# Tail of a recurrent attention block with a top-k feed-forward: output sums, variances, deviations and output projection in another form

### What is the reference?

```python
def step(St, inp):                       # one token, 16 heads
    kt, qt, vt, at, bt = inp
    err = jnp.einsum('bhij,bhj->bhi', St, kt) - vt
    Sn = at[..., None] * St - (bt[..., None] * err)[..., None] * kt[:, :, None, :]
    return Sn, jnp.einsum('bhij,bhj->bhi', Sn, qt)
...
var = out.var(-1, keepdims=True)
o = (out - mu) * jax.lax.rsqrt(var + 1e-05) * ln_g + ln_b
o = (o * sigmoid(x @ Wg.T)).reshape(Bb, Ss, H * DV)
attn = o @ Wo.T
...
x = layernorm(x + attn)
z = x @ ternary_quant(W_syn).T + b_syn
thresh = top_k(z, 102)[0][:, -1:]
hidden = where(z >= thresh, relu(z), 0.0)
x = layernorm(layernorm(x + hidden @ ternary_quant(W_out).T + b_out, gamma, beta))
```

### What does the change do?

The last chunk's blocks of leaves 3 to 6 are formed two at a time in the last two leaves, and only leaf 7 is left after the last step. The last chunk's result is summed in two parts, leaves 0 to 6 and leaf 7. Variances are matmuls with 32 columns of ones as weights, in four column tiles, so that a chunk's variances stand in rows of 128 values; their roots and reciprocals work on 128x128 tiles of a chunk, and a matmul with a selecting matrix (`pick`) spreads them. The output projection is done for each chunk as its gating ends: head h goes to column tile h % 4, ScalarE copies the four partial sums, and a matmul with four stacked 32x32 identities (`fold`) adds them. The filler matmuls before and after the projection are gone. The bias matmuls of the W_syn product stand ahead of the wait for its input, and its two halves are signalled one by one.

```diff
@@ -670,6 +670,16 @@
...
                 ps[:, bank, P * i:P * i + P].rearrange("p (g r h) -> p g h r", g=GROUPS, h=HG))
+    def late_at(r):
+        return H * sum(width[LATE:r])
+    def ahead_at(c, l):
+        if c + 1 < CHUNKS:
+            return (l - 3,) if l >= 3 else ()
+        return {3: (0,), 4: (1,), 5: (2,), 6: (3, 4), 7: (5, 6)}.get(l, ())
@@ -978,8 +986,7 @@
...
             if has_out(c):
-                if 3 <= l < LEAVES:
-                    r = l - 3
+                for r in ahead_at(c, l):
                     if r < 2:
@@ -1018,10 +1025,11 @@
...
                 norms["centre"](pe, l - 3)
-            if last and l >= 6:
-                if l == 6:
-                    pe.wait_ge(sig["pb_ev"], OUT_CHUNKS - 1)
-                norms["variances"](pe, l - 6)
+            if last and l == 6:
+                norms["variances"](pe, 0)
+                norms["variances"](pe, 1)
+            if last and l == 7:
+                norms["variances"](pe, 2)
             if l == LEAVES - 1 and not last:
@@ -1093,8 +1101,7 @@
...
         pe.wait_ge(sig["u"], STEPS)
-        pe.wait_ge(sig["pqadd"], LEAVES * (OUT_CHUNKS - 1) + LATE)
-        out_rest(CHUNKS - 1)
+        ahead_out(CHUNKS - 1, LEAVES - 1, B6, 0)
@@ -1221,6 +1228,8 @@
...
                     norms["squares"](act, l - 4)
+                if last and l == LEAVES - 1:
+                    norms["roots"](act, 0, 2)
                 if has_out(c) and l == 6:
@@ -1308,7 +1317,7 @@
...
             o = c - FIRST_OUT
-            dve.wait_ge(sig["dpq"], LEAVES * o + (r + 1 if r < LATE else LEAVES))
+            dve.wait_ge(sig["dpq"], LEAVES * o + (r + 1 if r < LATE or c + 1 == CHUNKS else LEAVES))
             part = flat(pq[:, :, LEAF * r:])
@@ -1335,20 +1344,26 @@
...
+        def summed(c, lo, hi):
+            o = c - FIRST_OUT
+            t = slice(LEAF * lo, LEAF * hi)
+            add(pq[:, :, t, :], pq[:, :, t, :], pb[:, :, t, :]).then_inc(sig["psum"], 1)
+            dve.wait_ge(sig["psum"], o + (1 if lo == 0 else 2))
+            for q in range(GROUPS):
+                ins = nc.vector.scalar_tensor_tensor(
+                    out=oa[:, o, HG * q:HG * q + HG, t].rearrange("p h t -> p t h"), in0=pq[:, q, t], scalar=1.0 / SCALE,
+                    in1=cio[:, q, LEAVES * o + lo:LEAVES * o + hi].rearrange("p l t h -> p (l t) h"), op0=ALU.mult, op1=ALU.mult)
+            return ins
         def late(c, r):
...
             o = c - FIRST_OUT
-            outputs(c, r, B6, H * sum(width[LATE:r]))
+            outputs(c, r, B6, late_at(r))
             if r == LEAVES - 1:
...
                 dve.wait_ge(sig["pb"], o + 1)
-                add(pq[:, :, :, :], pq[:, :, :, :], pb[:, :, :, :]).then_inc(sig["psum"], 1)
-                dve.wait_ge(sig["psum"], o + 1)
-                for q in range(GROUPS):
-                    ins = nc.vector.scalar_tensor_tensor(
-                        out=oa[:, o, HG * q:HG * q + HG, :].rearrange("p h t -> p t h"), in0=pq[:, q], scalar=1.0 / SCALE,
-                        in1=cio[:, q, LEAVES * o:LEAVES * o + LEAVES].rearrange("p l t h -> p (l t) h"), op0=ALU.mult, op1=ALU.mult)
-                ins.then_inc(sig["out"], 1)
+                summed(c, 0, LEAVES).then_inc(sig["out"], 1)
@@ -1400,12 +1415,19 @@
...
                     late(c - 1, l + LATE)
-                if has_out(c) and l >= 3:
-                    outputs(c, l - 3, DP[(l - 3) % 2], 0)
+                if m + 1 == STEPS:
+                    norms["inverse"](dve, 0)
+                if has_out(c):
+                    for r in ahead_at(c, l):
+                        outputs(c, r, DP[r % 2], 0)
             if c + 1 < CHUNKS:
                 boundary(c)
-        for r in range(LATE, LEAVES):
-            late(CHUNKS - 1, r)
+        dve.wait_ge(sig["pqadd"], LEAVES * (OUT_CHUNKS - 1) + LEAVES - 1)
+        dve.wait_ge(sig["pb"], OUT_CHUNKS)
+        summed(CHUNKS - 1, 0, LEAVES - 1)
+        outputs(CHUNKS - 1, LEAVES - 1, B6, 0)
+        dve.wait_ge(sig["pqadd"], LEAVES * (OUT_CHUNKS - 1) + LEAVES)
+        summed(CHUNKS - 1, LEAVES - 1, LEAVES).then_inc(sig["out"], 1)
@@ -1549,6 +1571,7 @@
...
     wo, xo, gam = sb("wo", [P, H, HID]), sb("xo", [P, HID]), sb("gam", [P, HID])
+    pick, fold = sb("pick", [P, BLOCKS, P]), sb("fold", [P, CHUNK])
@@ -1559,6 +1582,7 @@
...
     stats, mv, dev, rd = (sb(n, [P, 3, k]) for n, k in (("stats", 6), ("mv", 2), ("dev", 1), ("rd", 1)))
+    part = sb("part", [P, OUT_CHUNKS, HID])
@@ -1592,18 +1615,13 @@
...
-    def variances(pe, chunks):
-        for c in chunks:
-            for b in range(BLOCKS):
-                i = BLOCKS * c + b
-                mm = nc.tensor.matmul(ps[:, VAR if c == EARLY else EARLY_VAR, i:i + 1], squares(c)[:, P * b:P * b + P], ones[:, 0:1], start=True, stop=True)
+    def variances(pe, c):
+        pe.wait_ge(sig["sq"], c + 1)
+        pe.wait_ge(sig["gained"], max(c + 1, 2))
+        for b in range(BLOCKS):
+            mm = nc.tensor.matmul(ps[CHUNK * b:CHUNK * b + CHUNK, VAR[c], P * c:P * c + P], ones[:, 0:CHUNK], squares(c)[:, P * b:P * b + P], start=True, stop=True)
         mm.then_inc(sig["var_mm"], 1)
-    def early_variances(pe, c):
-        pe.wait_ge(sig["sq"], max(c + 1, 2))
-        pe.wait_ge(sig["gained"], max(c + 1, 2))
-        variances(pe, [c])
@@ -1611,25 +1629,22 @@
...
         act.wait_ge(sig["cent_mm"], c + 1)
+        if c == 0:
+            nc.scalar.activation(tried[:, :], eps, ACT.Sqrt)
         nc.scalar.activation(squares(c), ps[:, CENTRED[c], :], ACT.Square).then_inc(sig["sq"], 1)
...
-    norms.update(variances=early_variances, centre=centre, read=centred_read, squares=squared)
-    def root_first(act):
-        act.wait_ge(sig["var_mm"], EARLY)
-        nc.scalar.activation(rs[:, 0:EARLY * BLOCKS], ps[:, EARLY_VAR, 0:EARLY * BLOCKS], ACT.Sqrt, scale=1.0 / P, bias=eps).then_inc(sig["sd"], 1)
-    def inverted(dve, n, cols):
-        dve.wait_ge(sig["sd"], n + 1)
-        nc.vector.reciprocal(rs[:, cols], rs[:, cols]).then_inc(sig["step"], 1)
-        dve.wait_ge(sig["step"], n + 1)
-    def diagonal(dve, c):
-        nc.vector.tensor_tensor(squares(c).rearrange("p (b i) -> p b i", i=P), ident[:, :].unsqueeze(1).broadcast_to([P, BLOCKS, P]),
-                                     rs[:, BLOCKS * c:BLOCKS * c + BLOCKS].unsqueeze(2).broadcast_to([P, BLOCKS, P]), ALU.mult).then_inc(sig["diag"], 1)
+    def roots(act, lo, hi):
+        act.wait_ge(sig["var_mm"], hi)
+        nc.scalar.activation(rs[:, lo:hi, :], ps[:, VAR[lo], P * lo:P * hi].rearrange("p (c n) -> p c n", n=P), ACT.Sqrt, scale=1.0 / P, bias=eps).then_inc(sig["sd"], hi - lo)
+    def inverse(dve, c):
+        dve.wait_ge(sig["sd"], c + 1)
+        nc.vector.reciprocal(rs[:, c, :], rs[:, c, :]).then_inc(sig["inv"], 1)
+    norms.update(variances=variances, centre=centre, read=centred_read, squares=squared, roots=roots, inverse=inverse)
@@ -1644,46 +1659,62 @@
...
+            pe.wait_ge(sig["inv"], c + 1)
             for b in range(BLOCKS):
-                mm = nc.tensor.matmul(ps[:, SCALES[c], P * b:P * b + P], ones, squares(c)[:, P * b:P * b + P], start=True, stop=True)
+                mm = nc.tensor.matmul(ps[:, SCALES[c], P * b:P * b + P], pick[:, b, :], rs[:, c, :], start=True, stop=True)
             mm.then_inc(sig["rs_mm"], 1)
-        def keep_busy(n, bank=SPARE):
+        def heads(c):
+            pe.wait_ge(sig["gated"], c + 1)
+            for h in range(H):
+                i = h % HG
+                mm = nc.tensor.matmul(ps[CHUNK * i:CHUNK * i + CHUNK, HEADS[c], 0:HID], og[:, h, CHUNK * c:CHUNK * c + CHUNK], wo[:, h, :],
+                                      start=(h < HG), stop=(h >= H - HG))
+            mm.then_inc(sig["part_mm"], 1)
+        def folded(c):
+            pe.wait_ge(sig["part_ev"], c + 1)
+            return nc.tensor.matmul(ps[CHUNK * c:CHUNK * c + CHUNK, ATTN, 0:HID], fold[:, :], part[:, c, :], start=True, stop=True)
+        def keep_busy(n, bank):
...
         values_free(pe)
-        early_variances(pe, EARLY - 1)
+        pe.wait_ge(sig["loaded"], NL)
+        scales(0)
         start(pe)
         centre(pe, EARLY)
-        pe.wait_ge(sig["diag"], 1)
-        scales(0)
-        pe.wait_ge(sig["sq"], EARLY + 1)
-        variances(pe, [EARLY])
-        for c in range(1, EARLY + 1):
-            pe.wait_ge(sig["diag"], c + 1)
-            scales(c)
-        pe.wait_ge(sig["loaded"], NL)
-        pe.wait_ge(sig["gained"], EARLY)
-        keep_busy(5)
-        pe.wait_ge(sig["gated"], OUT_CHUNKS)
-        for h in range(H):
-            mm = nc.tensor.matmul(ps[:, 1, 0:HID], og[:, h, :], wo[:, h, :], start=(h == 0), stop=(h == H - 1))
-        mm.then_inc(sig["attn"], 1)
-        keep_busy(5)
-        pe.wait_ge(sig["x1"], 1)
-        for k in range(KT):
-            mm = nc.tensor.transpose(ps[:, 2, k * P:(k + 1) * P], x1[:, k * P:(k + 1) * P], ident[:, :])
-        mm.then_inc(sig["xt_mm"], 1)
+        scales(1)
+        variances(pe, EARLY)
```

(68 more changed lines are left out.)

### What did one profiled run look like?

The page is one execution under the profiler, slowest core; times in us unless marked ns, Lnnn a source line. Parts: engine busy times, 40 slices in busy tenths (PEclk is TensorE's granted clock), DMA queues, the critical chain, the costliest instruction groups (busy, mean ns, idle before and its releaser), DMA issues.

```text
span 691.3 us, 16527 instructions; the slowest of 8 cores (685.0 to 691.3 us)
## 1 busy us (share of the span) xinstructions
PE 614.7 (89%) x5980; PEld 438.7 (63%) x5980; DVE 507.6 (73%) x1305; ACT 296.9 (43%) x906; POOL 389.5 (56%) x477
## 2 busy tenths in 40 slices
PE   5979898799979989999999898989898989988985
PEld 2444454567857677786776766767575766677553
DVE  3598999865747778677677787876869787745495
ACT  2786787755644433533434434333333333130100
POOL 8073946744736486676776957856383938550000
PEclk9999999979998999999999999999999999998999
DMA  8139787776173461543624414224040220360000
GB/s 256 41 105 316 207 279 235 204 219 215 33 199 125 151 208 68 171 139 122 229 85 148 139 54 177 92 93 151 20 143 28 97 75 17 97 241 1 0 0 9
DMA packets 50485, 89.65 MB, mean 130 GB/s; under 512 B 3922, under 2 KB 32083, under 8 KB 48100
## 3 DMA queue, kind: packets, MB, share of 16 engines
q1 hardware_dynamic: 50404, 88.58, 39.6%
HBM read 63.40 MB, written 24.84 MB: 128 GB/s over the span
## 4 chain that ended last, share of the span: by engine, by line
PE 47%; issue 18%; DVE 15%; POOL 14%; ACT 3%; DMA 2%; SPq 1%; POOLq 0%; DVEq 0%; ACTq 0%
PE ps L856 17%; DVE p_gp L1237 5%; PE ps L851 4%; PE ps L898 4%; PE ps L218 2%; PE ps L836 2%; PE ps L862 2%; POOL p_pr L405 2%; DVE p_zw L1813 2%; PE ps L880 2%; DVE p_top L1807 2%; PE ps L921 2%; POOL p_vr L395 2%; POOL p_pq L1412 2%; POOL p_wd L1412 2%
## 5 line engine op out<-in xcount | busy, mean ns | idle before, releaser
L1412 POOL TENSOR_TENSOR p_wd<-p_wd,p_rows 128x128 f32<-128x128 f32 (+2 forms) x95 | 107.6, 1132 | 89.1 <-DVE p_wd L1237 83.9
L856 PE MATMUL ps<-p_wd,p_gp 128*128 128x128 f32 x672 | 113.0, 289 | 0.0
L218 PE MATMUL ps<-p_xT,p_w 128*128 128x512 f32 (+1 forms) x256 | 97.2, 534 | 11.4 <-DMA p_w<-wpack 7.8
L1237 DVE TENSOR_TENSOR p_gp<-ps,keep_mn 128x256 f32<-128x256 f32 x224 | 101.8, 490 | 3.7 <-PE ps L851 3.7
L1100 ACT ACTIVATE p_rows<-ps 128x128 f32<-128x128 f32 (+1 forms) x128 | 39.4, 308 | 147.2 <-PE ps L836 146.5
L856 PEld LDWEIGHTS ps<-p_wd,p_gp 128*128 128x128 f32 x672 | 90.1, 193 | 14.7 <-issue 10.1
L305 DVE SCALAR_TENSOR_TENSOR p_y<-ps,p_cw,p_y 128x511 f32<-128x511 f32 (+2 forms) x144 | 79.5, 604 | 14.3 <-ACT p_y L248 14.0
L218 PEld LDWEIGHTS ps<-p_xT,p_w 128*128 128x128 f32 x256 | 47.0, 197 | 62.5 <-issue 54.6
L1241 DVE SCALAR_TENSOR_TENSOR p_u<-ps,keep_sc,p_ru 128x128 f32<-128x128 f32 x128 | 44.7, 349 | 46.2 <-PE ps L856 44.8
L1412 POOL TENSOR_TENSOR p_state<-p_state,p_decay 128x512 f32<-128x512 f32 x56 | 72.0, 1286 | 0.0
L1241 DVE SCALAR_TENSOR_TENSOR p_first<-ps,keep_sc,p_rows 128x128 f32<-128x128 f32 x128 | 45.2, 353 | 31.9 <-PE ps L856 25.2
(11 more groups left out here) (201 smaller groups left out, 1244.2 us busy)
## 6 DMA issues: line engine op xcount, KB each, us to landing
p_decay<-scratch_ac SPq DMA_DIRECT2D x14, 1024.0 KB, 4.9
p_w<-wpack SPq DMA_DIRECT2D x16, 512.0 KB, 11.0
p_ia<-scratch_ia SPq DMA_DIRECT2D x14, 512.0 KB, 3.7
p_ke<-scratch_ke SPq DMA_DIRECT2D x14, 512.0 KB, 4.6
p_rows<-scratch_al SPq DMA_DIRECT2D x104, 64.0 KB
scratch_ia<-p_ia SPq DMA_DIRECT2D x2, 2048.0 KB, 9.7
scratch_ke<-p_ke SPq DMA_DIRECT2D x2, 2048.0 KB, 11.4
scratch_ia<-p_ia SPq DMA_DIRECT2D x2, 1792.0 KB, 7.2
```

The source lines that it names most:

```text
L218: mm = nc.tensor.matmul(ps[:, BANK[u], 0:n], w[hg % 2][:, what, k, hh, :], xT[:, k, lo:S], start=(k == 0), stop=(k == KT - 1))
L856: return nc.tensor.matmul(out, lhsT, rhs, start=False, stop=True, skip_group_check=True)
L1237: mul = lambda o, a, b: nc.vector.tensor_tensor(o, a, b, ALU.mult)
L1412: mul = lambda o, a, b: nc.gpsimd.tensor_tensor(o, a, b, ALU.mult)
```

### How fast was the old version?

| what | value |
|---|---|
| time, median of 3 runs | 693.31 us (692.24 to 693.33) |
| span of the profiled execution, slowest core | 691.3 us (cores: 685.0 to 691.3) |
| mean granted TensorE clock of the two dies (of 1) | 0.984 and 0.980 |
| busy over the span: TensorE, VectorE, GpSimd, ScalarE | 89%, 73%, 56%, 43% |
| the last step's `u` done | 618.18 us after the start |
| last centring starts | 623.67 us |
| output projection | 635.31 to 642.49 us |
| product with W_syn done, search starts | 651.06 us |
| search done | about 678.3 us |

### What happened to the run time?

Faster: a run takes 0.69% less time than it did.

The kernel after takes 0.9931 of the time of the kernel before, with a 95% interval of 0.9904 to 0.9957: 4.8 us of 693 us less, or 3.0 to 6.7 us by the interval, which gives about 688.3 us. These figures leave out the executions in which the cores of one die showed a lower granted clock and took longer.

What follows compares the result with a forecast made beforehand. One dependent chain after the last of 128 recurrence steps was taken to set the end. Gains of 2.5 (projection), 2.3 (synapse product) and net zero (VectorE) made 4.8 us, from 693.3 to 688.5 us, range 685.3 to 691.8.

Steps and rivals of the forecast that it cites:

- Output projection: After the last gating: column tiles leave some 3.5 us where there were 7.2; 3.7 us free, less 1.2, so 2.5 us.
- the queue of matmuls ahead: On TensorE before the last chunk's heads: scales, heads and folds of all chunks, part at 1.2 GHz, take 1.2 us off.
- the 3.5 forecast: Last chunk's projection: 32 passes about 2.6 us, ScalarE copy 0.4, fold about 0.45; some 3.5 us instead of 7.2.
- W_syn product: Bias matmuls move ahead of x1, first half's copy runs under the second half, less a 0.4 us copy: 2.3 to 2.4 us.
- the way in which the change could lose: Half clock through all heads, folds and synapse product adds some 8 us, ending at about 697 us; slower had chance 0.06.
- Sum in two parts and reciprocals: On VectorE: four reciprocals, about 0.95 us each, cost some 0.8 us more; the two-part sum gives about as much back: zero.
- Half clock at the centring: Granted clock of 0.50 behind TensorE's idle gap before the last centring was expected to stay, within the 1.2 us taken off.

### Why the total came out as forecast though its parts did not

**Main cause.** The kernel became 4.8 us faster (0.69%, 3.0 to 6.7 us by the interval) because the serial chain behind the last recurrence step holds 5.8 us less work, with about 0.5 us more lost to TensorE's clock. At full clock the kernel before needs 68.26 us from the last step to the end, as five cores showed when TensorE's idle gap ahead of the last centring was filled with six matmuls; the kernel after needs 62.47 us, as its one undisturbed core showed. The profiled executions had 70.76 and 65.48 us in the mean.

| stretch, us at full clock | before | after | gain | gain in the profiled executions |
|---|---|---|---|---|
| last step to last gating | 14.40 | 12.87 | 1.53 | 3.36 |
| last gating to residual (projection) | 7.27 | 5.41 | 1.86 | 1.86 |
| W_syn product, from its input x1 to the first pairing of the search | 7.15 | 4.74 | 2.41 | 0.06 |
| sum | | | 5.80 | 5.28 |

**Output projection: forecast 2.5 us, measured 1.86.** The projection in column tiles chunk by chunk was forecast to save 3.7 us, less 1.2 for the queue of matmuls ahead and the half clock. With the single projection put back the stretch from the last gating to the residual grew by 1.86 us, to 7.27. The term that was mis-sized is the queue. In the timeline of core 7 of the kernel after the last gating ends at 630.97 us, and the last chunk's matmuls (its heads) start at 632.90, behind those of the chunk before: 1.93 us at full clock, where 1.2 was allowed even with part of it at half clock. From there to the residual it took 3.48 us, as the 3.5 forecast, though its parts differ: 32 passes take 1.95 us and not 2.6, for the forecast doubled the 41 ns of a 128-column pass where a 256-column pass took 61; folds of other chunks between them, and 0.62 us for the last fold where 0.45 was forecast, use up the difference. What the tiles save in the last chunk is in part spent waiting for those of the third. The Trainium skill, in "TensorEngine Tiling (Array Packing)", section "Key Properties", says that different tiles can load weights and multiply in parallel; the trace agrees, with 7.8 us for 128 passes of 256 columns, 61 ns each, against 224 ns for a pass of the single projection (7.17 us for 32).

**W_syn product: forecast 2.3 to 2.4 us, measured 0.06.** The size of the work was right: moving the two bias matmuls ahead of x1 and handing the first half over early takes the stretch from 7.15 to 4.74 us, on the one core whose clock stayed at 2.4 GHz. On the seven others TensorE fell to 1.2 GHz there, and the eight passes took up to 6.1 us instead of 3.7. This step of the forecast failed: it kept the half clock where the kernel before had it, at the centring, and named a half clock in the product only as the way in which the change could lose. What brings the half clock on is shown by four runs. With the filler matmuls back in the wait for x1 and the bias matmuls behind it, all eight cores kept 2.4 GHz and took 7.15 us. With the bias matmuls left in their new place, but with a 128-row identity as weights instead of one row of ones, all eight kept 2.4 GHz and took 4.74 us, though the idle waits beside them and the column tiles were unchanged. With the full-width projection put back and the one-row bias matmuls kept, all eight fell to 1.2 GHz for about 3 us; with only the output sum put back, on the same chip as the identity weights, all eight fell too, and took 6.4 to 7.8 us. So in these kernels the clock falls behind the two microseconds of one-row matmuls (on 23 of 24 cores) and not behind the same ones with the 128-row identity (on none of 8). An idle wait in their place does it too: where 128-row weights with rows of zeros came in late, the three cores that waited 2.1 us or more for them fell. Whether the short waits behind them, 0.26 and 0.47 us, are needed for it as well, no run shows. The Trainium skill, in "TensorE: Matmul & The Clock Gate", section "The HAM clock gate", has the gate set by how busy TensorE has been recently. The trace agrees only in part: PE was recorded as busy for all of the 2.00 us of those bias matmuls in which the clock began to fall (0.85 in the mean).

**Sum in two parts and reciprocals: forecast zero, measured 1.5 us of work.** The forecast set the cost of four 128-column reciprocals, 0.8 us more than the diagonals and small reciprocals that they replace, against an equal gain of the last chunk's output sum in two parts. The reciprocals cost what it said, 0.94 us each. But both terms of the difference were mis-sized. With the output sum put back, the last centring started 6.05 us after the last step instead of 4.41, so forming the blocks of leaves 3 to 6 early and summing in two parts is worth 1.64 us, where 0.8 was allowed. The chain alternates between GpSimd and VectorE from leaf to leaf, and adding leaf 4 before the last step's end starts all of it earlier, and keeps the reciprocal out of its way: in the kernel before, which has no reciprocal there, the same stretch takes 5.46 us, so about 0.6 of the 1.64 us is the reciprocal's place. No run parts the early blocks from the sum in two parts. All the rest up to the last gating (variances and deviations as column tiles, reciprocals, no diagonals) comes to 14.52 us without the new sum against 14.40 us in the kernel before, at full clock: 0.1 us worse, where 0.8 was forecast.

**Half clock at the centring: forecast to stay, measured less.** All eight cores of the kernel before had it for 3 to 14 us around the last centring; after, four of eight had none. With the gap filled by six matmuls in the kernel before, it was gone on five of eight, and last step to end took 68.26 us there, against 70.76 in the mean of the kernel before. In the kernel after, last step to last gating took 12.87 us on the four cores without it and 13.53 in the mean. So of the 3.36 us gained there, 1.8 are clock. How much of that the new order causes and how much is chance of the execution is open in part: with the code of this stretch unchanged and only the W_syn stretch or its bias altered, three other kernels had the half clock here on five to seven of eight cores. Their mean up to the last gating was 13.7 and 13.8 us in two of them and 14.4 in the third (14.7 with a core that waited for its loads), so 0.9 to 1.5 us above full clock, where the kernel after lost 0.7 and the kernel before 2.5. All four kernels with the new order lost less than the kernel before, and the kernel after's own execution least.

**The sum.** 2.5 + 2.3 + 0 was forecast; 1.86 + 0.06 + 3.36 is what the profiled executions show. The total, 688.5 us forecast and about 688.3 measured, held by luck: 0.6 us too little from the projection and 2.3 us lost to the clock in the W_syn product were made good by 1.5 us of work and 1.8 us of clock ahead of the last gating, where nothing was forecast.

### What carries over to other kernels?

In a serial tail, price each stretch at full clock from the one core that kept it, and list the loss to the clock apart, core by core: a stretch that reads 7.1 us in the mean was 4.7 us of work here. Before filler matmuls are taken out, look at what takes their place, since matmuls with one row of weights filled the time and did not keep the clock, while the same ones with 128 rows did at the same cost (1.98 us for two at full clock). Where two engines alternate over a chain of small pieces, start the first piece a step earlier, and put no other operation between the pieces.

### What did the runs show of the hardware?

- The clock fell to 1.2 GHz behind 2 us of matmuls with weights of one row, although PE was recorded as busy all the time: on seven of eight cores of the kernel after and on all eight in two other kernels, and on none of eight with a 128-row identity as weights.
- A transfer into 127 partitions (rows of zeros for the bias) ran at 26 GB/s, with 6% of the time of the 16 DMA engines, one engine's share; five of eight cores waited for it, one for 4 us. The Trainium skill, in "DMA: Bandwidth & Descriptors", section "Why a DMA increments its semaphore by 16 and not by 1", has a transfer of 127 partitions on a single engine, as 127 has no divisor up to 16 but 1; the trace agrees. Loaded into 128 partitions, as much data (512 KB) made no core wait for it.
- Fillers cost their full time when the clock has already fallen: six took 4.4 to 4.8 us on three cores and moved the centring from 5.5 to 8.35 us after the last step, where on the five others they took 2.8 us and moved nothing.
